# Sums, V additions and loads put at other places in an attention and feed-forward layer on eight cores

## The chip, the cores and the metric

The kernel runs on the 8 cores of one Trainium2 chip, the same program on each with other rows of the input. The metric is the device time of the slowest core, in microseconds (us). TensorE multiplies matrices, VectorE and ScalarE work on tiles, GpSimd (POOL) issues the loads of the weights, SyncE (SP) the other transfers.

## The reference

One layer on x of shape (4, 2048, 2048), cut to what matters:

```python
xn = layernorm(x)
q, k, v = heads(xn @ Wq.T + bq), heads(xn @ Wk.T + bk), heads(xn @ Wv.T + bv)
q, k = rope(q), rope(k)
feats = lambda z: concat(sin(p), cos(p)) / sqrt(128)      # p = (z / |z|) @ R.T
kv = einsum('bhsf,bhsd->bsfd', feats(k), v)               # sums over heads, per token
s = einsum('bhsf,bsfd->bhsd', feats(q), kv) @ Wo.T + bo
hidden = fwht(silu(xn @ W1.T) * (xn @ W3.T))              # Walsh-Hadamard over 8192
out = x + s * silu(hidden @ W2.T)
```

## The kernel before

Each core has 1024 tokens. Every engine has its own program, written out by hand; the engines meet only at semaphores, and each works through its list in order. An instruction that waits therefore holds all behind it on its engine.

**Attention, steps gs = 0 to 66** (to 361 us). Steps 0 to 47 project K and Q, one unit (a head's 512 tokens) a step; steps 48 to 63 are V's, `value(v)` with v = gs - 48. A unit passes on with a fixed lag: in step gs VectorE works on unit gs - 1 (rope) and on unit y = gs - 13: `phase(y)`, `turn(y)`, `remain(y)` (L1207 to L1222), three operations in a row; ScalarE takes the sine of unit gs - 14. `phase(y)` needs a broadcast load BC(y) (L496, SP), which is issued when `remain(y - 3)` is done, three buffers being there. The norms of eight units go to RD once (L492) and the loads of the next eight come from there; the last such round is ahead of unit 40, and its reciprocal is `norm_out` (L1248). `value_add(v)` (L1257) adds V's bias on VectorE in step v + 49, after phase, turn and remain. `turn_value(v)` (L482) moves the finished V tile into VS with four transfers; SP issues them between the broadcast loads, that of v after BC(v + 39). `value(v)` waits for `value_add(v - 2)`. From step 58 on scores and mixes run between V's products; `mix(0)` (L816) needs the transfer of V tile 8.

**The output projection** follows (L840, L886, to 444 us).

**The feed-forward product, 32 groups** (to 1259 us). The two up products are made by a Strassen scheme with 7 products of half size for each of two weight matrices, z = 0, 1: the groups' order on TensorE is A11B11, A12B21, S2T2, S1T1, S3T3, S4B22, A22T4, each for both z (L937), with four hadamard matmuls (L900) between them. VectorE makes the weight sums T1 = B12 - B11, T2 = B22 - T1, T4 = B21 - T2, T3 = B22 - B12 (`weight_sum`, L1364), adds products (`output_sum`, L1371), gates (`gate`, L1388), does butterflies of the Walsh-Hadamard transform (L1397, L1398) and sums of the down weights (`quad_sums`). `weight_sum(1, g, z)` waits until both weight tiles of group g and z have landed (W<-W, L643); they lie in a ring, and GpSimd loads the tile of the next group when T4 of this one is made and A12B21 is done. From group 19 on butterflied tiles are also spilled to HBM.

**The down product, 7 products** P5, P3, P2, P1, P6, P7, P4 of 256 matmuls each (L959). P3, P2 and P1 read W2U, f32 in HBM, the others TD, bf16. During P1 VectorE makes the stationary tiles of P6 (`s3_s2`, L1437 and L1441), pair by pair as P1 has used them, and then adds P1's eight banks (`add_kept`, L1451); P6 may write a bank when its addition is done. `finish` then makes the outputs from s tiles (L560) and x tiles (L555) that SP loads: x after P3, s after P2.

Of the kernel before, what the change touches and what calls it, by code (L numbers as in the profile page):

```python
# [29 lines left out]
NV = 16  # L30
# [109 lines left out]
def build_program():  # L140
# [317 lines left out]


    def sync_program(sp):  # L460
        sp.dma_start(BKQ[:, :], BKQD.ap()).then_inc(d_cst32, 16)
# [12 lines left out]

        def turn_value(v):
            hf, tt = divmod(v, 8)
            if v == 0:
                sp.wait_ge(s_xn, 16)
                sp.wait_ge(s_tr, 32)
            sp.wait_ge(s_va, v + 1)  # L480
            for j in range(4):
                sp.dma_start(bass.AP(VS, (hf * 4 + j) * 16 * 64 * 128 + tt * 8 * 128, [[64 * 128, 16], [1, 1024]]),  # L482
                             bass.AP(VT[v % 4], j * 128, [[512, 128], [1, 128]])
                             ).then_inc(d_v[v % 4], 16)

        for tile in range(10):
            load_tile(tile)
        for y in range(NUNIT):
            b, x, n, c = unit(y)
            if x == 0:  # L490
                sp.wait_ge(s_hi, b + 1)
                sp.dma_start(RD[b, :, :], NM[0:8, :]).then_inc(d_rd, 16)  # L492
                sp.wait_ge(d_rd, 16 * b + 16)
            if y >= NBC:
                sp.wait_ge(s_r, y - NBC + 1)
            sp.dma_start(BC[y % NBC][:, :], bass.AP(RD, y * 512, [[0, 128], [1, 512]])).then_inc(d_bc[y % NBC], 16)  # L496
            if y >= 39:
                turn_value(y - 39)
        for v in range(9, NV):
            turn_value(v)  # L500

# [71 lines left out]

        sp.wait_ge(s_dn, 8 * (P3 + 1))
        for o in range(NXR):
            load_x(o)
        sp.wait_ge(s_dn, 8 * (P2 + 1))
        for o in range(16):
# [451 lines left out]
    def scalar_program(a):  # L1030
# [48 lines left out]
        def mix_out(p):  # L1079
            a.wait_ge(s_mx, p + 1)  # L1080
            a.copy(free(MIXT, p // 2 * 1024 + p % 2 * 32, (16, 2), (64, 16), (1, 16), row=64 * 256),
                   free(P[6 + p % 2], 0, (256, 2), (16, 16), (1, 16), row=512)).then_inc(s_me, 1)

        for gs in range(NSTEP + NTAIL):
# [16 lines left out]
            for p in pairs_at(gs, MIX_STEP):  # L1101
                mix_out(p)

        def evict(g, tc, h):
# [76 lines left out]
    def vector_program(v):  # L1181
# [95 lines left out]
        for gs in range(NSTEP + NTAIL):  # L1277
# [4 lines left out]
            if gs >= 9 and (gs - 9) % 8 == 0 and (gs - 9) // 8 < 6:  # L1282
                norm_in((gs - 9) // 8)
            if gs >= 10 and (gs - 10) % 8 == 0 and (gs - 10) // 8 < 6:
                norm_out((gs - 10) // 8)
# [9 lines left out]
            if 0 <= y < NUNIT:  # L1295
                remain(y)
            if NUNIT <= u < NSTEP:
                value_add(u - NUNIT)
            for p in pairs_at(gs, SCORE_STEP):
# [168 lines left out]
        for g in range(NPR):  # L1468
            if g > 0:
                gate(g - 1, 0, 1)  # L1470
            weight_sum(4, g, 0)
            if g > 0:
                gate(g - 1, 1, 0)
            weight_sum(4, g, 1)
# [9 lines left out]
            output_sum(g, 1, 1, 0)  # L1484
            if g < NPR - 1:
                weight_sum(1, g + 1, 0)
                weight_sum(1, g + 1, 1)
            output_sum(g, 1, 1, 1)
            gate(g, 1, 1)
            if g < NPR - 1:  # L1490
                weight_sum(2, g + 1, 0)
            output_sum(g, 0, 1, 0)
            if g < NPR - 1:
                weight_sum(2, g + 1, 1)
            output_sum(g, 0, 1, 1)
# [7 lines left out]
        for kp in range(32):  # L1503
            left_difference(kp)
            top(kp)
        for kp in range(32):
            s3_s2(kp)
        for o in range(8):
            add_kept(o)
        for o in range(8):  # L1510
            finish(o)
# [118 lines left out]
```

## Time and profile before

| | us |
|---|---|
| median of 3 runs (range) | 1674.24 (1667.81 to 1674.92) |
| the profiled execution | 1672.06 |
| its span, slowest core (core 3) | 1670.5 |
| spans of all cores | 1649.4 to 1670.5 |
| TensorE busy on core 3 | 1602.1 |
| VectorE, ScalarE, GpSimd busy | 991.4, 475.5, 204.8 |

Times in the rows are us from the start of the span. A row of the timeline has the start, the length, the engine (PE is TensorE, PEld its weight loads, DVE is VectorE, ACT is ScalarE, a q behind a name its queue of issues), the line of the kernel, the operation, out<-in and how many; in brackets is the idle time of the engine before it and who ended it. The share of TensorE's clock is 1.00 at 2.4 GHz and 0.50 at 1.2 GHz. The DMA share is the mean busy share of the core's 16 DMA engines; since packets overlap it can pass 1.

### The profile page before, as it was taken

What the parts mean: (1) busy time and instruction counts of PE and PEld (TensorE: products, weight loads), DVE (VectorE), ACT (ScalarE), POOL (GpSimd) and SP (SyncE); (2) the same over time, 40 slices, a digit from 0 to 9 for tenths busy, and PEclk for the clock granted to TensorE, in tenths of its full rate; (3) what the DMA queues carried; (4) which work ended last, traced back from release to release, by engine and by line L of the source; (5) the groups of instructions that cost most, each with busy time, mean ns of one, the idle gap of its engine ahead of it and who ended that gap; (6) DMA issues with size and microseconds to landing.
All of it is one profiled execution on the core that took longest, in us unless ns stands there. A gap on an engine that the chain in (4) does not pass through costs nothing.

```text
span 1670.5 us, 24397 instructions; the slowest of 8 cores (1649.4 to 1670.5 us)
## 1 busy us (share of the span) xinstructions
PE 1602.1 (96%) x7568; PEld 734.2 (44%) x7568; DVE 991.4 (59%) x1644; ACT 475.5 (28%) x779; POOL 204.8 (12%) x374
## 2 busy tenths in 40 slices
PE   4999998899999999999999999989999999989998
PEld 2444443544444444444444444434444444434443
DVE  4567886641256666777577777867657950340222
ACT  2666672300033333333333323323230110110111
POOL 3211110010011111111111101110111221111110
PEclk9999999999999999999999999999999999999999
DMA  9787766464689999999999999999999999968894
GB/s 217 175 155 158 181 148 140 81 133 92 120 161 165 168 171 179 156 170 167 167 171 168 182 172 185 180 171 183 175 182 273 189 162 170 171 176 252 207 287 159
DMA packets 117293, 289.03 MB, mean 173 GB/s; under 512 B 19968, under 2 KB 34304, under 8 KB 111024
## 3 DMA queue, kind: packets, MB, share of 16 engines
q0 software_dynamic: 54816, 192.44, 67.8%
q1 hardware_dynamic: 62352, 95.03, 20.3%
q8 instruction: 66, 1.08, 0.3%
q14 instruction: 59, 0.48, 0.1%
HBM read 386.15 MB, written 51.74 MB: 262 GB/s over the span
## 4 chain that ended last, share of the span: by engine, by line
PE 77%; DMA 14%; DVE 4%; issue 2%; SPq 1%; ACT 1%; POOL 0%; DVEq 0%; POOLq 0%; ACTq 0%
PE p L937 42%; PE p L959 19%; PE p L886 5%; PE p L748 5%; DMA W<-W 4%; DMA W<-W2U 4%; DMA BC<-RD 3%; PE p L840 2%; PE p L900 2%; DMA RD<-NM 1%; PE p L764 1%; SPq L482 1%; DVE BN L1192 1%; DVE NM L1248 1%; DMA W<-WKQ 1%
## 5 line engine op out<-in xcount | busy, mean ns | idle before, releaser
L937 PE MATMUL p<-XNTF,W 128*128 128x512 bf16 x2048 | 470.9, 381 | 0.0
L959 PE MATMUL p<-W,DT 128*128 128x512 bf16 x1792 | 392.8, 381 | 11.1 <-DMA W<-W2U 6.9
L937 PEld LDWEIGHTS p<-XNTF,W 128*128 128x128 bf16 x2048 | 200.8, 98 | 243.4 <-issue 3.9
L959 PEld LDWEIGHTS p<-W,DT 128*128 128x128 bf16 x1792 | 175.1, 98 | 228.3 <-issue 21.5
L937 PE MATMUL p<-XS,W 128*128 128x512 bf16 x1024 | 236.7, 379 | 0.0
L748 PE MATMUL p<-XNTA,W 128*128 128x512 bf16 x768 | 177.3, 385 | 1.9 <-ACT XNTA L1039 1.4
L937 PEld LDWEIGHTS p<-XS,W 128*128 128x128 bf16 x1024 | 100.2, 98 | 120.8
L643 POOL DMA_DIRECT2D W<-W x128 | 67.6, 528 | 672.1 <-PE p L937 589.3
L1364 DVE TENSOR_TENSOR W<-W 128x1024 bf16<-128x1024 bf16 x160 | 104.3, 685 | 36.8 <-DMA W<-W 36.1
L1397 DVE TENSOR_TENSOR DT<-DT 128x1024 bf16<-128x1024 bf16 x160 | 110.3, 689 | 16.5 <-ACT DT L1107 6.7
L748 PEld LDWEIGHTS p<-XNTA,W 128*128 128x128 bf16 x768 | 75.2, 99 | 92.2 <-issue 8.0
L1398 DVE TENSOR_TENSOR DT<-DT 128x1024 bf16<-128x1024 bf16 x160 | 109.4, 684 | 0.0
L1371 DVE TENSOR_TENSOR SNX<-SNX,p 128x512 f32<-128x512 f32 x64 | 43.9, 686 | 99.4 <-PE p L937 98.6
L1107 ACT CAST DT<-p 128x512 bf16<-128x512 f32 x128 | 75.0, 586 | 89.1 <-PE p L900 89.1
L1120 ACT COPY p<-p 128x512 f32<-128x512 f32 x64 | 36.5, 570 | 219.3 <-PE p L937 219.3
L1388 DVE TENSOR_TENSOR DT<-SIL,p 128x512 bf16<-128x512 bf16 x64 | 43.9, 685 | 84.9 <-PE p L937 84.8
L886 PE MATMUL p<-W,MIXT 128*128 128x512 bf16 x384 | 83.0, 379 | 0.0
L1441 DVE TENSOR_TENSOR DT<-DT 128x512 bf16<-128x512 bf16 x32 | 13.6, 426 | 107.8 <-PE p L959 104.6
L764 PE MATMUL p<-W,XNTA 128*128 128x512 bf16 x256 | 63.8, 397 | 5.8 <-DVE VT L1257 5.8
L1336 DVE TENSOR_TENSOR STG<-p,BOB 128x512 bf16<-128x512 f32 x32 | 22.1, 691 | 75.7 <-PE p L886 65.2
L1463 DVE TENSOR_TENSOR XR<-XR,DT 128x512 f32<-128x512 f32 x24 | 16.6, 693 | 80.3 <-DMA XR<-XFFN 78.4
L1135 ACT ACTIVATE SIL<-SNY 128x512 bf16<-128x512 f32 x32 | 20.2, 630 | 147.7 <-DVE SNY L1371 147.7
(116 smaller groups left out, 1596.9 us busy)
## 6 DMA issues: line engine op xcount, KB each, us to landing
W<-W POOLq DMA_DIRECT2D x128, 512.0 KB, 9.9
PB<-W2U POOLq DMA_DIRECT2D x32, 1024.0 KB, 15.8
TD<-PB SPq DMA_DIRECT2D x32, 1024.0 KB, 20.5
W<-TD POOLq DMA_DIRECT2D x64, 512.0 KB, 10.5
W<-W2U POOLq DMA_DIRECT2D x48, 512.0 KB, 18.5
W<-WKQ POOLq DMA_DIRECT2D x24, 512.0 KB, 9.8
BC<-RD SPq DMA_DIRECT2D x48, 256.0 KB, 6.3
W<-WO POOLq DMA_DIRECT2D x16, 512.0 KB, 9.0
```

Of the source, the lines that this page charges most:

```text
L643: g.dma_start(wslot(n, 0, 2048), bass.AP(src, j * 128 * 2048, [[2048, 128], [1, 2048]])).then_inc(d_w[slot_of(n)], 16)
L748: ins = t.matmul(P[2 + u % 2][:, :], wslot(n, k * 128, 128), free(XNTA, c * 4 * DM + k * 128, (DM, 4), (1, 128), row=NK * TOK), start=(k = ...
L764: ins = t.matmul(P[2 + gs % 2][:, :], XNTA[:, tt * DM + k * 128:tt * DM + k * 128 + 128], wslot(n, (k % 4) * 512, 512), start=(k == 0), st ...
L886: ins = t.matmul(P[WB[r]][:, :], MIXT[:, m * 1024 + r * 128:m * 1024 + r * 128 + 128], wslot(n, (m % 4) * 512, 512), start=(m == 0), stop= ...
L937: ins = t.matmul(P[b][:, :], w, x_part(p, k), start=(k == 0 and p in (A11B11, S1T1)), stop=(k == 7), skip_group_check=True)
L959: return t.matmul(P[DB[b]][:, :], stationary(r, kp, b // 2), w, start=(kp == 0 and r in (P5, P1, P2)), stop=(kp == 31), skip_group_check=True)
L1107: a.copy(u_home(2 * g + h, tc * 512, 512), P[6 + w % 2][:, :]).then_inc(s_he, 1)
L1364: v.tensor_tensor(out, one, two, op=ALU.subtract).then_inc(s_tw, 1)
L1371: v.tensor_tensor(kept, kept, P[bank(g, p, z)][:, :], op=ALU.add).then_inc(s_cc, 1)
L1388: v.tensor_tensor(u_home(a, tc * 512, 512), SIL[w % 2][:, :], other[:, :], op=ALU.mult).then_inc(s_gate, 1)
L1397: v.tensor_tensor(slot_ap(new, 0, TOK), one, two, op=ALU.add).then_inc(s_bf, 1)
L1398: v.tensor_tensor(two, one, two, op=ALU.subtract).then_inc(s_bf, 1)
```

## The change

Five edits; no computation is added or left out.

- In the groups' loop of VectorE `weight_sum(1, g)` and `weight_sum(2, g)` stand at the head of group g instead of among the output sums of group g - 1. Those of group 0 stay ahead of the loop.
- `value_add` of a step stands ahead of `norm_out`, phase, turn and remain of that step.
- `turn_value(0)` to `turn_value(7)` are issued by ScalarE, in steps 50 to 57, `turn_value(8)` to `(15)` by SP after the last broadcast load.
- The x and s tiles are first loaded when P1's first bank is done, instead of after P3 and after P2.
- The last four `s3_s2` stand behind the eight `add_kept` of P1.

```diff
--- before.py
+++ after.py
@@ -457,6 +457,17 @@
         return tile % 2, (tile - 6) // 2 + 2
 
 
+    def turn_value(q, v):
+        hf, tt = divmod(v, 8)
+        if v == 0:
+            q.wait_ge(s_xn, 16)
+            q.wait_ge(s_tr, 32)
+        q.wait_ge(s_va, v + 1)
+        for j in range(4):
+            q.dma_start(bass.AP(VS, (hf * 4 + j) * 16 * 64 * 128 + tt * 8 * 128, [[64 * 128, 16], [1, 1024]]),
+                        bass.AP(VT[v % 4], j * 128, [[512, 128], [1, 128]])
+                        ).then_inc(d_v[v % 4], 16)
+
     def sync_program(sp):
         sp.dma_start(BKQ[:, :], BKQD.ap()).then_inc(d_cst32, 16)
         sp.dma_start(PHASE[:, :], PHASED.ap()).then_inc(d_cst32, 16)
@@ -471,17 +482,6 @@
             sp.dma_start(XBUF[b][:, :],
                          bass.AP(src, (tile % 8) * 128 * DM, [[DM, 128], [1, DM]])
                          ).then_inc(d_x[b], 16)
-
-        def turn_value(v):
-            hf, tt = divmod(v, 8)
-            if v == 0:
-                sp.wait_ge(s_xn, 16)
-                sp.wait_ge(s_tr, 32)
-            sp.wait_ge(s_va, v + 1)
-            for j in range(4):
-                sp.dma_start(bass.AP(VS, (hf * 4 + j) * 16 * 64 * 128 + tt * 8 * 128, [[64 * 128, 16], [1, 1024]]),
-                             bass.AP(VT[v % 4], j * 128, [[512, 128], [1, 128]])
-                             ).then_inc(d_v[v % 4], 16)
 
         for tile in range(10):
             load_tile(tile)
@@ -494,10 +494,8 @@
             if y >= NBC:
                 sp.wait_ge(s_r, y - NBC + 1)
             sp.dma_start(BC[y % NBC][:, :], bass.AP(RD, y * 512, [[0, 128], [1, 512]])).then_inc(d_bc[y % NBC], 16)
-            if y >= 39:
-                turn_value(y - 39)
-        for v in range(9, NV):
-            turn_value(v)
+        for v in range(8, NV):
+            turn_value(sp, v)
 
         for q in range(NWO):
             dc, r = divmod(q, 8)
@@ -571,10 +569,9 @@
             if o < 16:
                 load_s(o + 16)
 
-        sp.wait_ge(s_dn, 8 * (P3 + 1))
+        sp.wait_ge(s_dn, 8 * P1 + 1)
         for o in range(NXR):
             load_x(o)
-        sp.wait_ge(s_dn, 8 * (P2 + 1))
         for o in range(16):
             load_s(o)
         for o in range(16):
@@ -1100,6 +1097,8 @@
                 copy_fill(8 + (gs - 20) // 4, (gs - 20) % 4)
             for p in pairs_at(gs, MIX_STEP):
                 mix_out(p)
+            if 0 <= gs - 50 < 8:
+                turn_value(a, gs - 50)
 
         def evict(g, tc, h):
             w = ended(g, tc, h) - 1
@@ -1281,6 +1280,8 @@
                 stats(2 + gs)
             if gs >= 9 and (gs - 9) % 8 == 0 and (gs - 9) // 8 < 6:
                 norm_in((gs - 9) // 8)
+            if 0 <= gs - 1 - NUNIT < NV:
+                value_add(gs - 1 - NUNIT)
             if gs >= 10 and (gs - 10) % 8 == 0 and (gs - 10) // 8 < 6:
                 norm_out((gs - 10) // 8)
             y, u = gs - LAG, gs - 1
@@ -1294,8 +1295,6 @@
                 rope_sin(u)
             if 0 <= y < NUNIT:
                 remain(y)
-            if NUNIT <= u < NSTEP:
-                value_add(u - NUNIT)
             for p in pairs_at(gs, SCORE_STEP):
                 mask(p)
             if 16 <= gs < 48 and gs % 4 == 0:
@@ -1468,9 +1467,12 @@
         for g in range(NPR):
             if g > 0:
                 gate(g - 1, 0, 1)
+                weight_sum(1, g, 0)
+                weight_sum(1, g, 1)
+                gate(g - 1, 1, 0)
+                weight_sum(2, g, 0)
+                weight_sum(2, g, 1)
             weight_sum(4, g, 0)
-            if g > 0:
-                gate(g - 1, 1, 0)
             weight_sum(4, g, 1)
             weight_sum(3, g, 0)
             weight_sum(3, g, 1)
@@ -1482,16 +1484,9 @@
             if g > 0:
                 quad_sums(g - 1)
             output_sum(g, 1, 1, 0)
-            if g < NPR - 1:
-                weight_sum(1, g + 1, 0)
-                weight_sum(1, g + 1, 1)
             output_sum(g, 1, 1, 1)
             gate(g, 1, 1)
-            if g < NPR - 1:
-                weight_sum(2, g + 1, 0)
             output_sum(g, 0, 1, 0)
-            if g < NPR - 1:
-                weight_sum(2, g + 1, 1)
             output_sum(g, 0, 1, 1)
             for i, j in TAKEN[g][2]:
                 butterfly(i, j)
@@ -1503,10 +1498,12 @@
         for kp in range(32):
             left_difference(kp)
             top(kp)
-        for kp in range(32):
+        for kp in range(28):
             s3_s2(kp)
         for o in range(8):
             add_kept(o)
+        for kp in range(28, 32):
+            s3_s2(kp)
         for o in range(8):
             finish(o)
         for o in range(8, 16):
```

## Rows read from the trace of the kernel before

**Rows 1.** The page: its first line, and part 1, TensorE's busy time

```profile
span 1670.5 us, 24397 instructions; the slowest of 8 cores (1649.4 to 1670.5 us)
PE 1602.1 (96%) x7568; PEld 734.2 (44%) x7568; DVE 991.4 (59%) x1644; ACT 475.5 (28%) x779; POOL 204.8 (12%) x374
```

**Rows 2.** Waits of TensorE, core 3: who for whom, us, times, longest

```profile
PE p L900 <- DVE DT L1388: 10.4, 5, 3.5
PE p L959 <- DMA W<-W2U: 6.9, 7, 1.4
PE p L764 <- DVE VT L1257: 5.8, 2, 4.1
PE p L816 <- DMA VS<-VT: 4.2, 1, 4.2
PE p L959 <- DVE DF L1451: 4.1, 3, 3.6
```

**Rows 3.** The view of all cores: span and granted clock of core 4

```profile
core 4: 1669.0 us, clock 0.990
```

**Rows 4.** Waits of TensorE on core 4, same columns

```profile
PE p L900 <- DVE DT L1388: 13.7, 7, 3.8
PE p L959 <- DMA W<-W2U: 4.1, 3, 3.0
```

**Rows 5.** Sums by stretch: length, PE busy (x), clock, DMA share, GB/s

```profile
444.00:930.00 486.00, 486.00 (x2253) 1.00 0.96 167
930.00:1259.00 329.00, 318.56 (x1460) 0.99 1.02 179
```

**Rows 6.** Timeline, a group whose weights land late: start, us, what

```profile
993.50 0.69 DVE L1364 TENSOR_TENSOR W<-W 128x1024 bf16<-128x1024 bf16 x1 [6.71 <-DMA W<-W]
995.91 0.58 PE L900 MATMUL p<-DT,H128s 128*128 128x512 bf16 x1 [3.52 <-DVE DT L1388]
```

**Rows 7.** Timeline, a group without such a wait

```profile
1022.26 0.38 PE L900 MATMUL p<-DT,H128s 128*128 128x512 bf16 x1
1024.04 0.68 DVE L1364 TENSOR_TENSOR W<-W,T2z 128x1024 bf16<-128x1024 bf16 x1
1031.54 1.67 PE L937 MATMUL p<-XS,T2z 128*128 128x512 bf16 x7
```

**Rows 8.** Timeline, the V steps

```profile
272.92 0.69 DVE L1211 TENSOR_TENSOR BC<-QK,BC 128x512 f32<-128x512 bf16 x1 [6.55 <-DMA BC<-RD]
275.82 17.77 PE L764 MATMUL p<-W,XNTA 128*128 128x512 bf16 x68 [4.11 <-DVE VT L1257]
288.06 0.69 DVE L1222 SCALAR_TENSOR_TENSOR RF<-TF,BC 128x512 f32<-128x512 f32 x1 [0.17 <-DVE TF L1215]
292.88 0.52 SPq L496 DMA_DIRECT2D BC<-RD  x1
302.11 0.46 PE L816 MATMUL p<-QB,VS 128*128 128x256 bf16 x2 [4.19 <-DMA VS<-VT]
```

**Rows 9.** Line 482, V's transfers: issue ns min/median/max, first and last start

```profile
L482 SPq DMA_DIRECT2D VS<-VT x64: 547/583/1605, 254.9 to 332.5; - x64
```

**Rows 10.** Sums by stretch, columns as in rows 5: after two waits

```profile
276.00:282.20 6.20, 6.20 (x16) 0.53 0.80 171
1492.30:1499.40 7.10, 6.56 (x14) 0.59 0.27 102
```

**Rows 11.** Timeline, from product P1 to product P6

```profile
1488.37 0.42 DVE L1441 TENSOR_TENSOR DT<-DT 128x512 bf16<-128x512 bf16 x1 [6.26 <-PE p L959]
1491.51 4.86 DVE L1451 TENSOR_TENSOR DF<-DF,p 128x512 f32<-128x512 f32 x8
1492.34 0.38 PE L959 MATMUL p<-W,DT 128*128 128x512 bf16 x1 [3.64 <-DVE DF L1451]
```

**Rows 12.** Timeline: the s tiles' loads, and VectorE after the first eight outputs

```profile
1427.50 19.32 SPq L560 DMA_DIRECT2D DT<-SD  x16
...
1546.43 0.69 DVE L1451 TENSOR_TENSOR XB<-XB,p 128x512 f32<-128x512 f32 x1 [23.71 <-PE p L959]
```

## The prediction

> **What bounds the kernel now.** First the page's head: TensorE is busy 1602.1 of 1670.5 us [rows 1], so only its idle 68 us, and the time it runs at a low clock, are to be had. The list of its waits says where they lie [rows 2]. Beside the kernel's start, which nothing here touches, there are five, and each has its place in the change: 10.4 us of hadamard (L900) waiting for a gate, 6.9 us for W2U weights, 5.8 us for V additions, 4.2 us for V's transfers, 4.1 us at L1451. Core 4 is only 1.5 us shorter [rows 3] with another mix of the same waits [rows 4], so it can become the slowest. Beside waits there is the clock: after the 4.1 us wait at 275.8 the next 6.2 us run at a granted 0.53, the 1.2 GHz level, and after the one at 1492 7.1 us run at 0.59 [rows 10]. Lost on top: 6.2 x 0.47 = 2.9 us and 7.1 x 0.41 = 2.9 us.
>
> **Part 1, the sums T1 and T2 of the next group move to that group's head.** No instruction is added: four VectorE subtractions of 0.68 us move, spaced about 0.61 us. The first 486 us of the groups have no idle time at all (2253 matmuls, 0.2157 us each); the last 329 us lack 10.4 us and have clock 0.99, so about 3.3 us more: 13.7 us [rows 5]. There the sum at L1364 waits 6.71 us for W, with two output sums and a gate queued behind it on VectorE, and TensorE's hadamard waits 3.52 us for that gate; it starts 2.41 us after the late sum did [rows 6]. In an undisturbed group that hadamard comes at 1022.26, so W must land by 1022.26 - 2.41 = 1019.85. In the new order the first to need T2 is the product S2T2 at 1031.54 [rows 7]. Ahead of it, once W is there: the second T1, a gate, the first T2, some 3 x 0.68 = 2.0 us. W may land until 1029.5: 9.6 us later.
>
> Is the new place free? VectorE comes to the group's head at about 1024.0 today [rows 7], and T2 is ready 4 x 0.61 = 2.5 us later, 5.0 us before TensorE asks. The loads of the next weights wait for T4, now made some 2.5 us later (about 1028), but also for the product A12B21, which ends only just before 1031.5: nothing is delayed. The first gate, butterflies and four quad sums slip 2.4 us, into idle time ahead of the output sums; their cover is gone where a group has most butterflies. So the move gives 9.6 us of slack, not 9.6 us per group. What that is worth depends on why W is late. The share of busy DMA engines is 1.02 there against 0.96 before [rows 5]: transfers are full, lateness builds up from group to group, and a wait is what lateness exceeds the slack. Slack then is used once. Bounds: 0 us (lateness grows by as much) and 13.7 us, on core 4 13.7 us and its clock. I take 8 us, the slack less 1.5 us for groups with full VectorE. These first four sums' own cost is nothing while the 5.0 us last.
>
> **Parts 2 and 3, V.** Today V addition 4 stands behind phase 40, which waits 6.55 us for a broadcast load until 272.92, and TensorE's step V6 waits until 275.82, 4.11 us [rows 8]. In the new order addition 4 goes first, and addition 5 of the next step is the one behind phase 40. Without its waits (5.8 us in all [rows 2]) V6 would start at 275.8 - 5.8 = 270.0 and V7 at 273.5. Addition 5 is ready at 272.92 + 4 operations of about 0.69 = 275.7; the reciprocal on which this broadcast depends is now behind one V addition, so 0.6 us later (0 to 1.1): V7 starts at 276.3, a wait of 2.8 us in place of 4.11. Today V7 starts at 282.2, after 16 slow matmuls [rows 10]. Gain 5.9 us, or 3.0 us if the clock falls after this wait too.
>
> The mix of pair 0 waits until 302.11 for V's transfer 8, which SP issues behind broadcast load 47 [rows 8]. That load was issued at 292.88, though the remainder that releases it ended at 288.75: SP was 4.1 us behind, with 4 transfers of 0.583 us per V tile [rows 9], 2.3 us of each step of 3.45 us. ScalarE takes 32 of these 64 issues, 8 x 2.3 = 18.7 us, in eight steps in which it has a sine (0.7 us) and little more: 3.1 of 3.45 us. Its sines queue behind them, and VectorE's remainder two units on waits for a sine; cover exists while one issue costs under 0.65 us. No row shows a DMA issued by ScalarE; bounds from L482 are 0.55 and 1.6 us, I take 0.58, the median of the same transfer. Then load 47 goes out when V7 starts + 2 steps + 4 operations: 276.3 + 6.9 + 2.8 = 286.0, and the mix 9.2 us after (302.11 - 292.88): 295.5. The mix wait stays about 4 us, but all of it comes 6 to 6.6 us earlier. I take 6 us, 2 to 8.
>
> One rule speaks against this part. The Trainium skill (DMA: Bandwidth & Descriptors, Issuing engines are not separate DMA queues) says that transfers from scalar, sync and gpsimd run interleaved on the same 16 engines, so a second issuer saves only issue time. By it only the 4.1 us of SP's backlog could be had here, for a total 2 us above mine. The row agrees in that the 4.1 us lie between release and issue.
>
> **Part 4, VectorE at the end of product P1.** The last four pairs at L1437/L1441 wait for the end of P1 and start at 1488.37; add_kept follows from 1491.51, and P6 stands still until 1492.34 [rows 11]. Waits of 4.1 us [rows 2] and 2.9 us of slow clock: 7.0 us. In the new order each bank of P1 ends 4 x 0.2157 = 0.86 us after the one before and its addition takes 0.61 us, so seven are done when P1 ends; the eighth is ready some 0.8 us later, needed after 7 matmuls, 1.5 us. The moved pairs are needed by P6 after 28 x 8 matmuls, 48 us. Gain 7.0 us (6 to 8).
>
> **Part 5, x and s tiles later.** 5 x and 16 s loads leave products P2 and P1, where SP alone took 19.3 us to issue the s loads [rows 12]; the 6.9 us of W2U waits lie in these two products. They now come some 6 us before P1's end, into P6, whose weights are bf16. Gain 6.5 us (3 to 8). SP's stores stand behind them, so the first eight outputs end some 8 us later; today VectorE stands idle 23.71 us after them until P6's first bank ends [rows 12], and P7's banks wait for it. If that were gone, each us beyond it would cost one.
>
> **Sum.** Core 3: 8 + 6 + 7 + 6.5 = 27.5, 1670.5 - 27.5 = 1643.0. Core 4 has 4.1 us of W2U waits: 8 + 5 + 7 + 4 = 24, 1669.0 - 24 = 1645.0, and becomes the slowest. The profiled execution took 1672.06 us, 1.56 over its span, and lies 2.2 us under the median of the runs (1674.24): 1646.6 by the profile, 1648.8 by the median. I say 1647.
>
> **Rivals.** (a) The transfers are the bound, and waits return. For it: DMA share 1.02 in the late groups [rows 5]; against it: three of four groups there have no wait at all, five waits in 13 groups [rows 2]. Part 1 then gives about 0, part 5 half: 1670.5 - 0 - 5 - 7 - 3.5 = 1655, time 1657. The Trainium skill is on its side (DMA: Bandwidth & Descriptors, Issuing engines are not separate DMA queues: all queues share the same 16 engines): an order of sums adds no bandwidth. (b) The late landings are single ones, and all 13.7 us go, on core 4 up to 18: 1645 - 10 = 1635. Against it is the same share. (c) ScalarE's issues cost 1.6 us: eight steps of 7.1 instead of 3.45 us, 29 us, of which V's waits hide about 10: 19 us lost in place of 6 won, 1647 + 25 = 1672, no change. (d) Slower: T2 is late in every group. From the point where VectorE comes to the head more than 5.0 us later than now, S2T2 waits each time; at 6 us it is 31 x 1 = 31 us, so 1647 + 31 = 1678, and 1709 at 7. VectorE's idle time in rows 6 and 7 speaks against it. (e) V additions change nothing, since the broadcast loads still bound the steps: 1652, within my range.
>
> **How the numbers follow.** Forecast with (e) 0.64, (a) 0.17, (b) 0.10, (c) 0.05, (d) 0.04. The range 1634 to 1661 takes in (a), (b) and the bounds of the parts. About 0.5%, 8 us, is what a measurement of this kernel can tell from no change. Faster 0.89, same 0.06, slower 0.05.
>
> **What would show it.** In the new profile: L1364's wait for W is no longer followed by one at L900; a wait of S2T2 at L937 for VectorE would show (a) or (d). The wait of the V steps is one of some 3 us, load 47 goes out within 1 us of its release, and the mix still waits some 4 us. The wait at L1451 and the low clock behind it are gone, those for W2U nearly. I am wrong if TensorE's idle time in the late groups stays at 10 us, or if ScalarE's issues show up in VectorE's waits.

## The result and the profile after

The changed kernel took 1652.84 us (median of 4 runs, 1645.18 to 1657.02) beside 1674.58 for the kernel before; the ratio is 0.9871, 95% interval [0.9825, 0.9917]. Predicted were 1647, range 1634 to 1661. In later runs, where the kernel before took 1656 to 1659 us, the changed kernel had 0.9878 [0.9848, 0.9908]. In some executions the four cores of a die ran at a lower granted clock (0.81 to 0.96) and took longer; the ratios leave out such executions, and the means over cores such dies.

The page's head and TensorE's busy time, the profiled execution of 1657.02 us [rows 1]:

```profile
span 1655.4 us, 24396 instructions; the slowest of 8 cores (1634.0 to 1655.4 us)
PE 1600.0 (97%) x7568; PEld 733.9 (44%) x7568; DVE 991.5 (60%) x1644; ACT 475.6 (29%) x779; POOL 204.8 (12%) x374
```

TensorE's waits on core 3, the same core as before [rows 2]: who for whom, us, times, longest.

```profile
PE p L897 <- DVE DT L1387: 12.5, 7, 2.8
PE p L813 <- DMA VS<-VT: 3.8, 1, 3.8
PE p L956 <- DVE XB L1450: 3.3, 1, 3.3
PE p L761 <- DVE VT L1256: 1.7, 1, 1.7
PE p L934 <- DVE SNX L1370: 1.5, 1, 1.5
```

The waits for W2U and the one at P1's end are gone, and that for V additions fell from 5.8 to 1.7 us. The wait of hadamard (now L897) grew from 10.4 to 12.5, and one is new: L956, the down product, for an addition to XB, between products P6 and P7. On core 0 that new wait is the longest of all:

```profile
PE p L956 <- DVE XB L1450: 7.2, 1, 7.2
```

The same stretches as in [rows 5], core 3 after (length, busy share of TensorE and the other engines, clock, DMA share, GB/s):

```profile
444.00:930.00 486.00, 486.00 (x2254) 220.31 (x2252) 333.86 (x527) 156.59 (x271) 51.20 (x97) 1.00 1.02 165
930.00:1259.00 329.00, 313.83 (x1415) 138.84 (x1414) 226.02 (x362) 96.99 (x169) 32.77 (x62) 0.98 1.03 177
```

The late groups are not better on this core: 15 us without a matmul in a stretch that had 10.4, though it holds the start of the down product too. By stages, averaged over the eight cores of one profiled execution each, the picture is another. V is the time from V's first product to the output projection's first; the up products run from the first matmul at L937 to the first at L959 (L934, L956 after), the down products from there to the last matmul. Without a wait the up products take 800.7 us and the down products 387.4; several runs below show both.

| us, mean of 8 cores | V | up products | down products |
|---|---|---|---|
| first comparison, before | 80.1 | 817.8 | 398.1 |
| first comparison, after | 75.6 | 812.5 | 391.6 |
| later runs, before | 79.9 | 809.5 | 397.1 |
| later runs, after | 75.8 | 801.2 | 389.2 |

(The later execution of the kernel before is c_before, on another chip than c_after, the later one of the changed kernel.) V won 4.5 and 4.1 us, the down products 6.5 and 7.9, the up products 5.3 and 8.3. In the first comparison the 5.3 hide a spread: six cores won 4 to 14 us, core 2 nothing (821.6, now 821.9), core 3 lost 9.7 (815.0 to 824.7). Core 3 is the slowest, so this loss is in the result.

**Why core 3 got later.** Timeline of core 3 after, one late group (start, length, what, idle before and who ended it):

```profile
1070.36 0.69 DVE L1363 TENSOR_TENSOR W<-W 128x1024 bf16<-128x1024 bf16 x1 [3.41 <-DMA W<-W]
1070.96 0.68 DVE L1387 TENSOR_TENSOR DT<-SIL,p 128x512 bf16<-128x512 bf16 x1
1071.56 0.69 DVE L1363 TENSOR_TENSOR T2z<-W,T1z 128x1024 bf16<-128x1024 bf16 x1
1071.89 0.38 PE L897 MATMUL p<-DT,H128s 128*128 128x512 bf16 x1 [1.42 <-DVE DT L1387]
1072.77 0.68 DVE L1363 TENSOR_TENSOR W<-W,T2z 128x1024 bf16<-128x1024 bf16 x1
1074.05 1.13 POOL L640 DMA_DIRECT2D W<-W  x2 [12.07 <-DVE W L1363]
1098.28 0.69 DVE L1363 TENSOR_TENSOR W<-W 128x1024 bf16<-128x1024 bf16 x1 [5.22 <-DMA W<-W]
```

The second T1 waits 3.41 us for W. Behind it stands the gate at 1070.96, and TensorE's hadamard, which comes just ahead of S2T2, waits 1.42 us for that gate. T2 and T4 (1072.77) stand behind it too, and GpSimd issues loads for the next group only at 1074.05, released by T4. One group on, the second T1 waits 5.22 us. In the kernel before these loads were issued 6.1 us after the start of a group (median of groups 16 to 30; 7.2 at the latest on any core with complete records), released by TensorE's product; here on core 3 the median is 9.1 and the latest 12.2.

That is not how the lateness began. Counted from 0, core 3 issues these loads 6.1 to 6.7 us after the group's start in groups 1 to 19, as before, and late from group 20 (929 us) on. But by then the slack was gone: from issue to landing they took 6.5 us in group 1 and 18.7 in group 19. All loads of W by L640 between 480 and 900 us on core 3, then the same stretch in the kernel before (L643):

```profile
DMA to landing us min/median/max: 8.6/15.3/22.5
```

```profile
DMA to landing us min/median/max: 5.8/9.0/12.9
```

Core 2 has a median of 15.2 there, the six other cores 9.0 to 10.4. So on cores 2 and 3 slower transfers had spent the slack while the issue times were still those of the old order; the late T4 came on top, and what it added on core 3 is not separated here. Cores 2 and 3 are neighbours that started the up products almost together (last section).

**The new wait at P7.** Timeline of core 0 after:

```profile
1464.12 19.95 SPq L558 DMA_DIRECT2D DT<-SD  x16
1484.18 0.97 SPq L564 DMA_DIRECT2D OUT<-XR  x1
1504.72 0.33 SPq L553 DMA_DIRECT2D XR<-XFFN  x1
1514.32 0.69 DVE L1462 TENSOR_TENSOR XR<-XR,DT 128x512 f32<-128x512 f32 x1 [27.41 <-DMA XR<-XFFN]
1528.02 4.86 DVE L1450 TENSOR_TENSOR XB<-XB,p 128x512 f32<-128x512 f32 x8
1528.85 16.34 PE L956 MATMUL p<-W,DT 128*128 128x512 bf16 x60 [7.19 <-DVE XB L1450]
```

SyncE issues sixteen s loads in 19.95 us; the first store follows at 1484.18 and lands 20.5 us later. The x tile of output 5 takes the first store's buffer and is issued when that store has landed, 1504.72. VectorE waits 27.41 us for it, ends output 7 at 1528.0, and only then adds to P6's banks, for which P7 waits 7.19 us (the clock is 0.63 in the 7.15 us behind it).

A second new wait stands at P5, the first down product: up to 3.8 us for its weights (W<-TD, core 1), which makes P5 61.4 us long instead of 55.7. Waits of this kind, for TD or for tiles read back from UD, are on some cores in seven of the nine traces with the sums at the head of the group, and in none of the five with the old order. The new order seems to pass some lateness on to the next stage; this was not tested.

**V.** Timeline of core 3 after: SyncE's last broadcast load and its first V transfer, and the first mix; then the view of line 467, ScalarE's issues (ns min/median/max, first and last start).

```profile
277.88 0.32 SPq L496 DMA_DIRECT2D BC<-RD  x1
278.29 0.69 SPq L467 DMA_DIRECT2D VS<-VT  x1
287.31 0.38 PE L813 MATMUL p<-QB,VS 128*128 128x256 bf16 x2 [3.79 <-DMA VS<-VT]
```

```profile
L467 ACTq DMA_DIRECT2D VS<-VT x32: 554/624/1699, 248.9 to 278.0; - x32
```

The remainder that releases load 47 ends at 277.80, and the load goes out at 277.88; before it was 4.1 us behind [rows 8].

### The profile page after: what moved, and what is told of

It is laid out like the page before. It is cut to its first block, busy times and chain, and to the rows that moved or that the text cites. A ratio compares the mean times of both kernels' runs of the same rounds, so it can differ in the third digit from the quotient of the medians.

```text
span 1655.4 us, 24396 instructions; the slowest of 8 cores (1634.0 to 1655.4 us)
## 1 busy us (share of the span) xinstructions
PE 1600.0 (97%) x7568; PEld 733.9 (44%) x7568; DVE 991.5 (60%) x1644; ACT 475.6 (29%) x779; POOL 204.8 (12%) x374
## 4 chain that ended last, share of the span: by engine, by line
PE 78%; DMA 14%; DVE 3%; SPq 2%; issue 2%; ACT 0%; DVEq 0%; POOL 0%; ACTq 0%; POOLq 0%
PE p L934 36%; PE p L956 20%; DMA W<-W 10%; PE p L745 9%; PE p L883 5%; PE p L837 2%; PE p L761 1%; PE p L897 1%; SPq L558 1%; DMA XR<-XFFN 1%; DMA OUT<-XR 1%; DMA W<-WKQ 1%; DMA XT<-XATT 1%; PE pt L728 1%; DVE BN L1191 1%
## 5 line engine op out<-in xcount | busy, mean ns | idle before, releaser
L934 PE MATMUL p<-XNTF,W 128*128 128x512 bf16 x2048 | 468.1, 379 | 1.5 <-DVE SNX L1370 1.5
L956 PE MATMUL p<-W,DT 128*128 128x512 bf16 x1792 | 391.1, 381 | 3.4 <-DVE XB L1450 3.3
L934 PEld LDWEIGHTS p<-XNTF,W 128*128 128x128 bf16 x2048 | 200.3, 98 | 243.2 <-issue 2.0
L956 PEld LDWEIGHTS p<-W,DT 128*128 128x128 bf16 x1792 | 175.6, 98 | 218.4 <-issue 8.8
L934 PE MATMUL p<-XS,W 128*128 128x512 bf16 x1024 | 236.7, 379 | 0.0
L934 PEld LDWEIGHTS p<-XS,W 128*128 128x128 bf16 x1024 | 100.3, 98 | 121.3 <-issue 1.0
L640 POOL DMA_DIRECT2D W<-W x128 | 67.7, 530 | 511.1 <-PE p L934 276.0
L1396 DVE TENSOR_TENSOR DT<-DT 128x1024 bf16<-128x1024 bf16 x160 | 110.3, 689 | 12.9 <-ACT DT L1106 3.1
L745 PEld LDWEIGHTS p<-XNTA,W 128*128 128x128 bf16 x768 | 74.8, 98 | 91.1 <-issue 6.1
L1335 DVE TENSOR_TENSOR STG<-p,BOB 128x512 bf16<-128x512 f32 x32 | 22.1, 691 | 75.8 <-PE p L883 65.1
L934 PE MATMUL p<-XS,T2z 128*128 128x512 bf16 x256 | 66.0, 405 | 1.2 <-DVE T2z L1363 0.9
```

The source lines that it names most:

```text
L640: g.dma_start(wslot(n, 0, 2048), bass.AP(src, j * 128 * 2048, [[2048, 128], [1, 2048]])).then_inc(d_w[slot_of(n)], 16)
L745: ins = t.matmul(P[2 + u % 2][:, :], wslot(n, k * 128, 128), free(XNTA, c * 4 * DM + k * 128, (DM, 4), (1, 128), row=NK * TOK), start=(k = ...
L934: ins = t.matmul(P[b][:, :], w, x_part(p, k), start=(k == 0 and p in (A11B11, S1T1)), stop=(k == 7), skip_group_check=True)
L956: return t.matmul(P[DB[b]][:, :], stationary(r, kp, b // 2), w, start=(kp == 0 and r in (P5, P1, P2)), stop=(kp == 31), skip_group_check=True)
L1396: v.tensor_tensor(slot_ap(new, 0, TOK), one, two, op=ALU.add).then_inc(s_bf, 1)
```

## The experiments

Each ratio is to the kernel before in the same runs. Beside it stands the mean span over the cores in all runs of a kernel (40 to 72 spans, standard error 0.5 to 0.9 us; the kernel before has 1646.8), which tells a part of some us better than the slowest core: the intervals of the single parts overlap with that of the whole change. The stages are from one profiled execution each.

| | ratio, 95% interval | mean core | V | up | down |
|---|---|---|---|---|---|
| changed kernel again (c_after) | 0.9878 [0.9848, 0.9908] | 1628.2 | 75.8 | 801.2 | 389.2 |
| part 1 undone (e1) | 0.9925 [0.9898, 0.9952] | 1633.4 | 75.6 | 808.9 | 389.0 |
| parts 2, 3 undone (e2) | 0.9934 [0.991, 0.9957] | 1634.4 | 81.0 | 804.1 | 389.9 |
| part 3 alone undone (e8) | 0.9899 [0.9867, 0.9931] | 1631.1 | 79.6 | 800.9 | 389.7 |
| part 4 undone (e3) | 0.9917 [0.9888, 0.9947] | 1634.5 | 75.4 | 800.7 | 395.1 |
| part 5 undone (e4) | 0.991 [0.988, 0.9939] | 1629.9 | 76.2 | 801.1 | 390.9 |
| part 5 in another form (e5) | 0.9846 [0.982, 0.9872] | 1625.5 | 75.1 | 800.7 | 387.4 |

**The changed kernel and the kernel before, again.**

> The changed kernel itself, once more, timed beside the kernel before in the same runs as the next three. If its gain of 1.3% belongs to the change and not to the chip of the first comparison, its ratio is again 0.987, some 1634 us against a kernel before of 1655. Undone parts had 0.991 to 0.9935, so each part would then be worth 0.4 to 0.65%, 6 to 11 us, as the prediction's terms say (8, 6, 7, 6.5). If the ratio is about 0.992, none of the parts moves the slowest core by itself. Theory A for the up products: with the sums at the head of the group they last 801 to 804 us where the kernel without part 1 took 809.

> The kernel before, one look beside the other runs, for its stages: where these runs put it 15 us under the first comparison's. Theory A (transfers alone differ): V's stretch is 80 us as in the first trace, P1 and P6 together about 119 us, the up products some 809 us instead of 817.8 on average, as without part 1 here. Theory B (all stages are shorter alike): V's stretch and P1 with P6 are shorter by 1% as well.

The gain is the change's: 0.9878. The kernel before has V 79.9 and down products 397.1 here, as in the first comparison (80.1, 398.1), but up products of 809.5 instead of 817.8. So the two sets of runs differ most where the transfers fill up (DMA share 1.02), and by 1 us at most in the two other stages: theory A of c_before, as far as one execution on another chip can tell. Here the changed kernel loses 0.5 us in the up products, there it lost 12.

**Part 1 undone.**

```diff
-                weight_sum(1, g, 0)
-                weight_sum(1, g, 1)
-                gate(g - 1, 1, 0)
-                weight_sum(2, g, 0)
-                weight_sum(2, g, 1)
...
             output_sum(g, 1, 1, 0)
+            if g < NPR - 1:
+                weight_sum(1, g + 1, 0)
+                weight_sum(1, g + 1, 1)
...
```

> Part 1 alone is undone: T1 and T2 of the next group stand among the output sums of the group before again. The prediction: 8 us lost, 1661 us. Theory A (from the trace of the changed kernel: where the transfers are behind, T4 stands behind the late T1 and T2, the loads that wait for T4 go out late, and the slack is used up; six cores won 4 to 14 us in the up products, cores 2 and 3 nothing): the up products last 801 + 13 to 20 us on every core again, cores 2 and 3 lose nothing, the slowest core 1 to 5 us: 1654 to 1658. Theory B (the move was worth nothing and cores 2 and 3 are as late as any): 1653, and the idle time of TensorE in the groups is as in the changed kernel on all cores.

Mean core 5.2 us longer (1633.4 - 1628.2), up products 7.7 us longer, all cores between 806 and 813. Core 0 of this run, TensorE's longest wait outside the start, and the late stretch; core 0 of the changed kernel in the same stretch has no idle time:

```profile
PE p L897 <- DVE DT L1387: 10.7, 7, 2.9
```

```profile
930.00:1228.00 298.00, 287.32 (x1327) 129.07 (x1326) 215.90 (x347) 91.19 (x160) 30.61 (x58) 1.00 1.02 180
```

```profile
930.00:1228.00 298.00, 298.00 (x1382) 135.02 (x1381) 224.25 (x357) 95.97 (x166) 31.17 (x59) 1.00 1.02 183
```

The order of the sums, at the same DMA share of 1.02, is worth these 7.7 us. They are all the lateness that there was (808.9 - 800.7 = 8.2) but 0.5, so they are no measure of the slack itself. Theory B falls; theory A had the up products too long (814 to 821) and the loss of the slowest core too small (1 to 5 us; by the ratios (0.9925 - 0.9878) x 1656 = 8, some 7 either way), since here the changed kernel has no late cores.

**Part 1 undone, with lighter loads.**

```diff
+            if kp >= 8:
+                g.dma_start(PB[kp % 2][:, 0:2048], bass.AP(W2, kp * 128 * 4096, [[4096, 128], [1, 2048]])
+                            ).then_inc(d_pb[kp % 2], 16)
+                return
```

> Part 1 is undone, and from the ninth of the loads of down weights for the sums on only half of the columns are loaded (the sums are made of old columns for the other half, so the down weights are wrong in part). One look, at the up products' length. Theory A (the weights' transfers are late since the DMA engines have no room: share 1.02): the share falls below 1, all cores have up products of 801 us and no wait for a gate at hadamard, where the same kernel with whole loads took 806 to 813 us. Theory B (the lateness comes of when the loads are issued, behind semaphores): the waits stay, 806 to 813 us.

From the ninth of these loads on half of each is left out, so part of the output is wrong; it is a test of the time alone. All eight cores have 800.7 us. Core 0, same stretches as above:

```profile
444.00:930.00 486.00, 486.00 (x2253) 220.29 (x2252) 332.01 (x524) 156.73 (x272) 51.52 (x98) 1.00 0.84 158
930.00:1228.00 298.00, 298.00 (x1382) 135.08 (x1381) 224.28 (x356) 96.96 (x168) 31.67 (x60) 1.00 0.82 164
```

The share fell to 0.82 and no hadamard waits, with the old order of the sums. The lateness is the transfers' (theory A); the semaphores that release the loads were the same.

**More to load.** The changed kernel, part 1 undone, and another order at the group's head, each with 128 KB more per group.

```diff
                 load_quads(pair)
+                g.dma_start(bass.AP(DX, pair * 128 * 256, [[256, 128], [1, 256]]),
+                            bass.AP(W2, pair * 128 * 4096, [[4096, 128], [1, 256]])).then_inc(d_dx, 16)
```

The other order at the head:

```diff
                 weight_sum(1, g, 0)
+                weight_sum(2, g, 0)
+                weight_sum(4, g, 0)
+                gate(g - 1, 1, 0)
                 weight_sum(1, g, 1)
-                gate(g - 1, 1, 0)
-                weight_sum(2, g, 0)
                 weight_sum(2, g, 1)
-            weight_sum(4, g, 0)
-            weight_sum(4, g, 1)
+                weight_sum(4, g, 1)
```

> The changed kernel with 128 KB more to load per group (a piece of W2 copied to a scratch tensor behind each of the 32 loads for the down weights' sums, which nothing reads; 4 MB in all, some 22 us at the 184 GB/s of an undisturbed group). The up products took 801 us here. Theory A (lateness builds up by the bytes, and the slack of 9.6 us is spent once): 801 + 22 less what is left of the slack, 810 to 825 us, with hadamard's gate or S2T2 waiting, and T4 late by as much as W. Theory B (there is room for the transfers, only the landing of single weights decides): 801 to 804 us.

> Part 1 undone, with the same 128 KB more per group. Without them it took 809 us on average. Theory A (the slack of part 1 is spent once): 8 to 10 us more than the changed kernel with the same extra loads. Theory B (rival (a) of the prediction: where transfers are the bound, the order of the sums is worth nothing): the same length within 2 us. Theory C (the later T4 of the changed kernel holds the next loads up): it is shorter than the changed kernel.

> The changed kernel with the same 128 KB more per group and another order at the head of a group: T1, T2, T4 of z = 0, the gate, then T1, T2, T4 of z = 1, so that the first T4 does not stand behind the sums of the second weights. Theory A (a T4 behind late sums holds the next loads up, and so lateness feeds itself): 3 to 10 us shorter up products than the changed kernel with the extra loads. Theory B (only the bytes count): the same within 2 us.

| with 128 KB more | up, mean | up, 8 cores | latest issue after T4 |
|---|---|---|---|
| changed order (x1) | 810.2 | 806.3 to 818.7 | 12.7 |
| part 1 undone (x2) | 817.1 | 815.7 to 818.8 | 7.2 |
| T4 of z = 0 earlier (x3) | 805.8 | 802.8 to 810.0 | 8.7 |

One execution each, of 1657.16 (x1), 1648.82 (x2) and 1643.52 us (x3): by the slowest core the changed order lost here, since cores 6 and 7 are late. The last column is the issue of the load that waits for T4 of z = 0, us after the group's start, six cores with complete records. Core 7 in the late groups with the changed order, then with T4 earlier:

```profile
930.00:1228.00 298.00, 287.07 (x1299) 127.54 (x1298) 212.12 (x340) 90.74 (x158) 34.96 (x66) 0.98 1.03 180
```

```profile
930.00:1228.00 298.00, 296.77 (x1373) 133.74 (x1372) 224.94 (x353) 95.26 (x165) 37.73 (x72) 1.00 1.03 186
```

Three things follow.

- Where transfers are the bound, the move is still worth 817.1 - 810.2 = 6.9 us on average, so the theories B of x1 and x2 fall. On cores 0 to 5 it is 817.15 - 807.72 = 9.4 us, close to the slack of 9.6 that was worked out: a slack that is spent once. The extra 22 us of bytes cost only 8 to 9 us (810.2 - 801.2, 817.1 - 808.9, taken between two chips), and x1 is at the lower edge of its theory A, so the estimate of 22 us was too simple.
- On cores 6 and 7 the move is worth about nothing (816.3 and 818.7 beside 817.2 and 816.9), as on cores 2 and 3 of the first comparison. As there, their transfers were slow before any load was issued late: between 480 and 900 us W took 13.8 and 14.1 us (medians) from issue to landing in x1, 8.9 to 9.8 on the other cores, 9.1 to 9.7 on all cores of x3.
- So the 810.2 - 805.8 = 4.4 us between x1 and x3 are not the price of T4's place alone. Cores 6 and 7 differ by 12.3 us on average and the six others by 1.8, within what the cores differ by among themselves: theory B of x3 fits these six, theory A is not shown. In x3 the load that waits for T4 of z = 0 goes out at 8.7 us at the latest, but that of z = 1 still at up to 12.9, where it came at 7.8 undisturbed. And x3 gives 2.6 us back in the down products (390.8, 388.2 in x1), where P5 waits.

**Parts 2 and 3 undone; part 3 alone undone.**

```diff
-            if 0 <= gs - 1 - NUNIT < NV:
-                value_add(gs - 1 - NUNIT)
...
+            if NUNIT <= u < NSTEP:
+                value_add(u - NUNIT)
```

```diff
-            if 0 <= gs - 50 < 8:
-                turn_value(a, gs - 50)
...
+            if y >= 39:
+                turn_value(sp, y - 39)
```

> Parts 2 and 3 are undone: V additions behind the phases, all of V's transfers in SyncE's queue. The prediction: 6 us lost (2 to 8), 1659 us. Theory A: the stretch from V's first product to the output projection is 80 us on average instead of 75.6 as in the changed kernel, 4 to 5 us lost: 1657. Theory B (ScalarE's issues cost what the additions win): no change, 1653.

> Part 3 alone is undone: all of V's transfers in SyncE's queue again, the V additions stay ahead of the phases. Parts 2 and 3 together won some 4 us from V's first product to the output projection. Theory A, as predicted (SyncE's backlog of 4.1 us at the last broadcast loads): the wait for V additions stays at 2 to 3 us, but the mix waits some 4 us longer, so the stretch loses some 4 us, 2 to 3 us of it over what the additions win: 1 to 4 us more than the changed kernel. Theory B (the order of the additions has won it all): the stretch is as short as in the changed kernel, no change.

With both undone V takes 81.0 us, with the additions ahead alone 79.6, with both 75.8. So 3.8 us are ScalarE's issues and 1.4 us the additions, and that 1.4 is within what V varies by: the three executions without either part have 79.9 to 81.0, the ten with both 74.8 to 77.3. Theory A of the first experiment holds, both theories B fall. In the second, theory A has the size but not the place: with part 3 alone undone the mix waits 5.2 us on average, only 1.1 more than in the changed kernel, V's additions are waited for 3.8 instead of 2.2, and the lower clock costs the rest. With both undone the up products, too, are 2.9 us longer than in the changed kernel, on five of the eight cores, all in the three pairs of neighbours that start under 2 us apart there (last section); that was not followed up.

**Part 4 undone.**

```diff
-        for kp in range(28):
+        for kp in range(32):
             s3_s2(kp)
         for o in range(8):
             add_kept(o)
-        for kp in range(28, 32):
-            s3_s2(kp)
```

> Part 4 alone is undone: all 32 pairs ahead of the eight additions to P1's banks. The prediction: the wait of 4 us between P1 and P6 and 2.9 us of low clock come back, 7 us lost (6 to 8): 1660 us. Theory A (the wait between P6 and P7, which is new, has its cause in SyncE's queue and not in this order, so it stays): 1660 as well, on core 0 both waits stand. Theory B (the end of the finishing of the first eight outputs is the bound there, and what the earlier start of P6 won is lost at P7): the wait at P7 shrinks by the 4 us by which P6 starts later: 1653 to 1656.

Timeline of core 0 at P6's start, and the sums of the stretch behind it:

```profile
1453.63 76.63 PE L956 MATMUL p<-W,DT 128*128 128x512 bf16 x336 [3.64 <-DVE DF L1450]
```

```profile
1453.60:1461.00 7.40, 7.28 (x16) 2.02 (x17) 6.88 (x13) 2.97 (x5) 0.00 (x0) 0.54 0.94 311
```

Wait and low clock are back, on every core: P1 up to P6 59.1 and P6 some 59.2 us, each 55.3 without a wait, 7.7 us together. But P7 waits nowhere now. The down products lose 5.9 us net, since those of the changed kernel lose 1.8 us themselves, 1.0 at P7 and 0.8 at P5 (mean of eight cores). So theory B is right about the place, P7, but only 1 us is given back there; the loss is near theory A's 7.

**Part 5 undone, and in another form.**

```diff
-        sp.wait_ge(s_dn, 8 * P1 + 1)
+        sp.wait_ge(s_dn, 8 * (P3 + 1))
         for o in range(NXR):
             load_x(o)
+        sp.wait_ge(s_dn, 8 * (P2 + 1))
         for o in range(16):
             load_s(o)
```

```diff
         for o in range(NXR):
             load_x(o)
-        for o in range(16):
+            load_s(o)
+        for o in range(NXR, 8):
             load_s(o)
...
-            if o < 16:
-                load_s(o + 16)
+            if o < 24:
+                load_s(o + 8)
```

> Part 5 alone is undone: x tiles after P3 and s tiles after P2. The prediction: waits for W2U in P2 and P1 come back, 6.5 us lost (3 to 8): 1659 us. Theory A (part 5 won 4 to 6 us in P2 and P1 and gave back 3 to 7 us between P6 and P7, where TensorE now waits for the additions behind the late first eight outputs): P2 and P1 together some 5 us longer, the wait of P7's first bank gone: 1652 to 1656. Theory B (the new wait at P7 is due to something else, as the order of the pairs): the wait at P7 stays, and 6.5 us are lost.

> Part 5 in another form: at the same place SyncE loads only x and s of the first eight outputs, alternating, and the s tile of output o + 8 behind the store of o. Theory A (the new wait between P6 and P7 comes of SyncE's queue: 16 s loads of some 1.2 us each stand ahead of the first store): that wait, up to 7.2 us with the low clock behind it, is gone on all cores, P6 and P7 last 55.3 us each: 3 to 7 us less than the changed kernel. Theory B (the landings of the first tiles are late since they run beside the weights of P6, whatever their order): the wait stays, no change.

Undone, W2U waits come back (up to 7.8 us, core 7; 2.6 on average), P6 and P7 last 55.3 us each (theory A as to the waits; theory B falls), and the net loss is 1.7 us in both views (390.9 - 389.2, 1629.9 - 1628.2), not clear of the standard errors of 0.9 and 0.7. By the ratios, which are of the slowest core, it is 5 us, some 7 either way. In the other form no core has a wait from P5 to P4: 387.4 us on all eight, theory A. Core 7 undone; then core 0 of the other form:

```profile
PE p L957 <- DMA W<-W2U: 7.8, 9, 1.4
```

```profile
1452.75 0.34 SPq L564 DMA_DIRECT2D OUT<-XR  x1
1458.19 0.33 SPq L553 DMA_DIRECT2D XR<-XFFN  x1
1472.50 0.69 DVE L1463 TENSOR_TENSOR XR<-XR,DT 128x512 f32<-128x512 f32 x1 [2.11 <-DMA XR<-XFFN]
1496.27 0.69 DVE L1451 TENSOR_TENSOR XB<-XB,p 128x512 f32<-128x512 f32 x1 [23.08 <-PE p L957]
```

The first store is issued 12 us after the first x load (1440.91) instead of 23.7 on core 0 of the first trace (1460.44), output 7 is done at 1473.2, and VectorE is idle for 23.08 us again before P7's additions. This version is the fastest that was run: 2.7 us under the changed kernel by the mean core (1625.5, 1628.2; standard errors 0.5 and 0.7); the intervals of the two ratios overlap. The head order of x3 was not run without the extra bytes, nor together with this form.

## Why the prediction was right, and where it was not

The time was 5.8 us above the forecast, inside the range. It is next to the 1652 of rival (e), but by chance: V won nearly what was forecast, and what is missing lies in the up products of core 3 and in part 5. Core 4, forecast as the slowest, was the shortest in the profiled execution (1634.0); core 3 was the slowest, with up products of 824.7 us. By single parts, mean core, the undone kernels give 5.2 + 6.2 + 6.3 + 1.7 = 19.4 us beside a whole of 1646.8 - 1628.2 = 18.6, so on the mean core the parts add up. Predicted, for core 3, were 8, 6, 7 and 6.5. For the slowest core the ratios give 8, 9, 6 and 5 us, each some 7 either way, too wide to tell the parts apart.

- **Part 1: slack right, one step wrong.** "9.6 us of slack, not 9.6 us per group" stands: 9.4 us on the six cores of x1 and x2 whose transfers were alike. Rival (a) had "about 0" for a bound of transfers; the transfers are the bound (0.82 against 1.02), and the slack is worth 6.9 us on average all the same. What failed is "The loads of the next weights wait for T4, now made some 2.5 us later [...]: nothing is delayed". That holds only while W is in time. Once T1 waits for W, T4 waits too, and the next loads go out up to 6 us late (12.2 instead of 6.1 on core 3). What this delay costs is not settled: 1.8 us on cores 0 to 5 of x1 and x3, within their spread. On core 3 of the first comparison 9.7 us were lost in place of 8 won, and there the slower transfers (15.3 against 9.0 us to landing) had spent the slack before the first late issue. Two signs were named: "L1364's wait for W is no longer followed by one at L900" did not come, since the gate between T1 and T2 serves a hadamard just ahead of S2T2 (12.5 us on core 3); and the sign of failure, "TensorE's idle time in the late groups stays at 10 us", was met on that core. The forecast also counted "three of four groups" without a wait, where five waits in 13 groups leave eight, and two output sums ahead of the late gate, where the trace has one.
- **Parts 2 and 3: size right, split wrong.** 4.1 to 5.2 us instead of 6 in V; the 6.2 of the mean core holds the unexplained 2.9 us of the up products. Load 47 went out 0.08 us after its release, the mix waits 3.8 us, and ScalarE's issue took 0.62 us (I took 0.58), so rival (c) falls. (The sum for the mix is 286.0 + 9.2 = 295.2, not 295.5; nothing hangs on it.) But what the text counted to the additions was mostly not there: 3.8 of the gain come with part 3, and as to the additions rival (e) is close to what happened. By the Trainium skill's rule (DMA: Bandwidth & Descriptors, Issuing engines are not separate DMA queues) a second issuer saves only issue time, which the forecast put at SyncE's backlog of 4.1 us; the runs agree with it, 3.8 us.
- **Part 4: right.** 7.7 us of wait and low clock are gone, 7 were predicted; 5.9 to 6.3 remain net.
- **Part 5: the mis-sized term.** Predicted 6.5, measured 1.7 on the mean core. Part of this is the yardstick: the 6.9 us of W2U waits were core 3's, the mean of the eight cores in the same trace is 2.3. The W2U waits went, as said. The rest is the danger that the text named, "If that were gone, each us beyond it would cost one", with outputs 8 us later against 23.71 us of idle time. On core 3 before, VectorE had ended output 7 at 1546.43 - 23.71 = 1522.7, 30.4 us after P6 started (1492.34); after, it ended 58.0 us after P6 started. On core 0 it was 34.8 us before and 61.9 after. That is 27 us later, not 8. The rule itself held: 27.6 - 23.7 = 3.9 us beyond on core 3, where P7 waits 3.3. I counted the issues of the s loads with the stores behind them, but not that the first store then took 20.5 us to land, that the x tile of output 5 waits for this landing, and VectorE for the x tile.

## What to carry to other kernels

Moving the reader of a late load back buys slack once, even where the transfers are full; but see how long the loads take from issue to landing over the whole loop, since slower transfers spend the slack, and look at what else sits behind that reader in its engine's order, above all anything that releases the next loads. When loads are moved later in a queue, follow the first round of the buffer ring to its end (load, use, store, landing, next load), since each link waits for the one before; here issuing half as many tiles first was better than both orders. And take parts that meet at one place (parts 4 and 5 at P6 and P7) as one sum.

## What was not expected of the hardware

- **An issue and a landing depend on what is queued.** Two views of the s loads, core 0, the changed kernel and then part 5 in the other form (issue ns min, median, max):

```profile
L558 SPq DMA_DIRECT2D DT<-SD x32: 415/698/4418, 1464.1 to 1572.8; - x32
```

```profile
L558 SPq DMA_DIRECT2D DT<-SD x32: 424/466/1167, 1441.3 to 1583.9; - x32
```

  With sixteen s loads in a row behind five x loads one issue took 1.25 us on average (19.95 / 16); of the first eight s loads of the other form one took 0.57. The stores' longest landing was 20.9 against 12.3 us.
- **Neighbouring cores that start together often lose more.** In the first comparison cores 2 and 3 started the up products 0.9 us apart and lost 21.2 and 24.0 us over 800.7; cores 0 and 1 were 6.2 us apart and lost 5.1 and 5.3. In x1 cores 6 and 7, 1.8 us apart, lost 15.6 and 18.0, the other pairs, 5.0 to 6.7 apart, 5.6 to 8.6. It shows early, in the time from issue to landing: 15 and 14 us on these two pairs against some 9 to 10 on the others, while all loads were still issued on time. Over 32 pairs in the eight runs that lose time there, the loss over the run's mean falls with the distance (up to 8 us) with a correlation of -0.64 for the pairs (0,1), (2,3), (4,5), (6,7) (each core's time counted from its own start), and of -0.24 to 0.12 for other pairings of the same cores. Other cases speak against it: in the first comparison cores 6 and 7, 7.8 us apart, lost 12.5 and 6.6, and with parts 2 and 3 undone cores 6 and 7, 0.9 apart, lost 0.0 and 4.1. No run set the distance on purpose, so this is a pattern and its cause stays open.
